# A two-stage graph network: the second pass' first product begins inside the first pass

**Trace summary.** How to read it: one execution, slowest core, us unless ns; L and a number is a source line. 1 busy time by engine, 2 the same in 40 slices (tenths; PEclk the granted TensorE clock), 3 DMA queues, 4 the chain that set the end, 5 groups by cost and what they waited for, 6 DMA issues and landing times.

```text
span 1362.6 us, 37086 instructions
## 1 busy us (share of the span) xinstructions
PE 1211.1 (89%) x12679; PEld 1061.0 (78%) x12679; DVE 919.2 (67%) x3252; ACT 578.7 (42%) x1324; POOL 982.2 (72%) x988
## 2 busy tenths in 40 slices
PE   5347999999999999994999999999995799999995
PEld 2346878878878888884999999999994577777774
DVE  8886777778778777874346756665554476777674
ACT  6847666566656665661133223143110232222221
POOL 9877777777777777774776766776775577777772
PEclk9956999999999999996899999999996699999997
DMA  5336666766676667668788788798787247655632
GB/s 144 96 113 183 194 212 216 221 202 208 196 217 199 194 193 211 202 195 255 218 255 261 195 260 258 197 266 255 205 257 179 72 108 165 150 123 130 147 96 55
DMA packets 259735, 255.64 MB, mean 188 GB/s; under 512 B 135605, under 2 KB 216298, under 8 KB 258647
## 3 DMA queue, kind: packets, MB, share of 16 engines
q1 hardware_dynamic: 219351, 170.82, 42.9%
q0 software_dynamic: 40192, 82.37, 22.5%
HBM read 179.85 MB, written 73.22 MB: 186 GB/s over the span
## 4 chain that ended last, share of the span: by engine, by line
PE 40%; POOL 23%; issue 13%; ACT 10%; ACTq 6%; DVE 4%; DMA 2%; SPq 1%; POOLq 0%; DVEq 0%
PE ps_product L2197 24%; POOL ring_parts L1116 19%; ACT adjacency L1268 8%; PE ps_banks L2151 6%; ACTq L1254 3%; PE ps_banks L2133 3%; PE ps_pack L2169 3%; ACTq L1305 2%; PE ps_pack L2170 2%; ACT packed_T L1318 1%; DMA ring_parts<-node_table,src_idx 1%; POOL test_flags L1072 1%; POOL violations L1073 1%; PE ps_pack L2179 1%; DVE code_onehot L1676 1%
## 5 line engine op out<-in xcount | busy, mean ns | idle before, releaser
L2197 PE MATMUL ps_product<-adjacency,table_parts 128*128 128x224 bf16 x4998 | 551.6, 260 | 0.4 <-DVE acc L1708 0.3
L2197 PEld LDWEIGHTS ps_product<-adjacency,table_parts 128*128 128x128 bf16 x4998 | 470.9, 99 | 2.3 <-DVE acc L1708 0.7
L1268 ACT CAST adjacency<-ps_banks 128x500 f32 (+1 forms) x532 | 339.7, 639 | 308.6 <-PE ps_banks L2151 218.7
L1116 POOL DMA_INDIRECT ring_parts<-node_table,src_idx x356 | 352.7, 991 | 151.5 <-issue 111.3
L1116 POOL DMA_INDIRECT ring_parts<-node_table_parts,src_idx x356 | 365.2, 1026 | 116.3 <-issue 105.8
L1116 POOL DMA_INDIRECT ring_parts<-node_table,packed_src x216 | 206.6, 956 | 87.1 <-issue 63.8
L2151 PE MATMUL ps_banks<-code_onehot,lo_onehot 128*128 128x400 bf16 (+2 forms) x1577 | 218.5, 259 | 34.4 <-ACT adjacency L1268 31.3
L1676 DVE TENSOR_SCALAR code_onehot<-code_iota,code_T 128x550 bf16<-128x550 bf16 x532 | 185.8, 374 | 47.5 <-PE ps_banks L2151 44.9
L2151 PEld LDWEIGHTS ps_banks<-code_onehot,lo_onehot 128*128 128x128 bf16 x1577 | 143.8, 116 | 95.0 <-issue 36.0
L1318 ACT COPY packed_T<-ps_pack 67x96 f32 x346 | 81.3, 235 | 185.1 <-PE ps_pack L2170 162.4
L2169 PE MATMUL ps_pack<-pack_onehot,edge_in 128*67 128x96 f32 x692 | 112.9, 260 | 11.3 <-ACT packed_T L1318 7.5
(11 more groups left out here) (301 smaller groups left out, 1562.4 us busy)
## 6 DMA issues: line engine op xcount, KB each, us to landing
kept_tiles<-adjacency SPq DMA_DIRECT2D x105, 406.0 KB
adjacency<-kept_tiles SPq DMA_DIRECT2D x105, 406.0 KB
edge_in<-in_edge_attr_dram SPq DMA_DIRECT2D x207, 128.0 KB
packed_attr<-packed_T SPq DMA_DIRECT2D x8, 864.0 KB, 6.8
adjacency<-packed_attr SPq DMA_DIRECT2D x6, 1152.0 KB, 9.6
ring_parts<-node_table,src_idx POOLq DMA_INDIRECT x356
ring_parts<-node_table_parts,src_idx POOLq DMA_INDIRECT x356
node_table_parts<-table_parts SPq DMA_DIRECT2D x7, 672.0 KB
```

The source lines that it names most:

```text
L1116: gps.indirect_dma_start(to, None, rows, bass.IndirectOffsetOnAxis(index, 0)).then_inc(gathered[s], 16)
L1268: nc.scalar.copy(adjacency[:, b, :, bass.ds(at, n)], count_columns(m, 0, n).rearrange("p n b -> p b n")).then_inc(chunk_copied, 1)
L2197: product = mm(ps_product[:, 0:USED], table_parts[:, k, part, :], adjacency[:, buffer_of(c, tile), k, 0:USED], start=(k == 0 and part == 0 ...
```

**Timings so far.**

| | before |
|---|---|
| time, median of 3 (lowest to highest) | 1370.1 us (1367.29 to 1375.4) |
| time of the profiled execution | 1364.33 us |
| its span | 1362.6 us |
| PE busy | 1211.1 us (89%) |
| PE weight loads busy | 1061.0 us (78%) |
| POOL busy | 982.2 us (72%) |
| DVE busy | 919.2 us (67%) |
| ACT busy | 578.7 us (42%) |
| DMA traffic | 255.64 MB, mean 188 GB/s |
| mean granted PE clock | 0.939 of full speed |

**Computes.**

```python
h = relu(layernorm(x))
for W, b in ((W1, b1), (W2, b2)):            # stage 0: two graph convolutions
    h = h @ W
    norm = dinv[src] * dinv[dst]             # dinv = 1/sqrt(degree), self loops counted
    h = segment_sum(h[src] * norm[:, None], dst, n) + b
x = x + h
h = relu(layernorm(x))                       # stage 1: filtered convolution
C = 0.5 * (cos(edge_weight * pi / 5) + 1) * (edge_weight < 5)
Wf = (silu(edge_attr @ mlp_w1 + mlp_b1) @ mlp_w2 + mlp_b2) * C[:, None]
agg = segment_sum((h @ lin1_w)[src] * Wf, dst, n) / max(count, 1)[:, None]
x = x + silu(agg @ lin2_w + lin2_b) @ lin_w + lin_b
```

**Change tried.** Six of the seven parts (42 of 49 blocks) of pass 2's product over tile 0 are issued in pass 1: 28 blocks in its last 4 slots, 14 between the five packs that stand between the passes. Slot 0 of pass 2 holds the last 7 blocks. The other 18 products are spread over slots 1 to 69 (before, 19 products over slots 0 to 67). For this the table parts are loaded one a slot in the last six slots of pass 1's last product, each as that product has used it, instead of six at once after it; and the first kept tile of pass 2 is loaded, two parts a slot, in pass 1's last slots instead of at the start of pass 2. The attributes of pass 3 lie in six pieces of 3 groups instead of two of 9, in as much space; the first two pieces are loaded in pass 2's last two slots.

```diff
-FIRST_PRODUCT = 0
+EARLY_SLOTS, EARLY_BLOCKS = 4, 28
-REST_SLOTS = 7
+REST_SLOTS = 5
-PIECE = 9
+PIECE, PIECES = 3, 6
...
+        early = [(0, k) for k in range((PARTS - 1) * BP)]
+        for i, part in enumerate(spread(EARLY_BLOCKS, EARLY_SLOTS)):
+            plan.early[slots - EARLY_SLOTS + i] = early[part.start:part.stop]
+        plan.early[slots] = early[EARLY_BLOCKS:]
...
-        at = [FIRST_PRODUCT + (slots - REST_SLOTS) * order // TILES for order in range(TILES + 1)]
+        at = [0] + [1 + (slots - REST_SLOTS - 1) * order // (TILES - 1) for order in range(TILES)]
         for order, tile in enumerate(plan.tiles):
-            place_product(plan, order, at[order], at[order + 1] - at[order])
+            if order:
+                place_product(plan, order, at[order], at[order + 1] - at[order])
+            else:
+                plan.products[0] = [(0, k) for k in range((PARTS - 1) * BP, NB)]
+                plan.adds[1] = 0
...
+    TABLE_SLOT = max(PLAN[1].adds) - LAST_PRODUCT + 1
...
-                sp.wait_ge(part_used[1], PARTS * len(KEPT))
+                sp.wait_ge(part_used[1], PARTS * (len(KEPT) - 1) + i + 1)
...
-                    wait(sp, hidden_done, PIECE * (i - 1))
+                    wait(sp, hidden_done, PIECE * (i - PIECES + 1))
...
-                        for i in range(PARTS):
-                            load_tile(LOADED[0], i)
+                        load_tile(LOADED[0], PARTS - 1)
...
-                        if c == 1 and n == max(plan.adds):
-                            for i in range(PARTS - 1):
-                                load_table(i)
+                        if c == 1 and 0 <= n - TABLE_SLOT < PARTS - 1:
+                            load_table(n - TABLE_SLOT)
+                        if c == 1 and n in plan.early:
+                            turn = n - min(plan.early)
+                            for i in range(2 * turn, min(2 * turn + 2, PARTS - 1)):
+                                load_tile(LOADED[0], i)
...
-                        if c == 2 and n == SLOT_COUNT[2] - REST_SLOTS + 2:
+                        if c == 2 and n == SLOT_COUNT[2] - REST_SLOTS + 1:
                             sp.wait_ge(part_used[2], PARTS * TILES)
                             late_params()
-                            for i in range(2):
-                                load_piece(i)
+                        if c == 2 and n in (SLOT_COUNT[2] - 2, SLOT_COUNT[2] - 1):
+                            load_piece(n - SLOT_COUNT[2] + 2)
...
-                    if h % PIECE == 2 and h > PIECE:
-                        load_piece(h // PIECE + 1)
+                    if h % PIECE == 0:
+                        load_piece(h // PIECE + 2)
...
+                    if c == 2 and order == 0:
+                        pe.wait_ge(tile_added[1], len(KEPT))
...
+                        for piece in plan.early.get(n, []):
+                            multiply(2, *piece)
                         nodes_at(n)
...
-                        for batch in batches(plan.packs.get(last, [])):
+                        between, pieces = batches(plan.packs.get(last, [])), plan.early[last]
+                        for batch, share in zip(between, spread(len(pieces), len(between))):
                             for q in batch:
                                 pack(q, batch)
+                            for piece in pieces[share.start:share.stop]:
+                                multiply(2, *piece)
```

More of the change, by code:

```diff
@@ L83 @@
     loads: dict = field(default_factory=dict)
+    early: dict = field(default_factory=dict)
     packs: dict = field(default_factory=dict)
@@ L185, in first_pass @@
         add_slots = {KEPT[order]: s for s, order in plan.adds.items()}
+        early = [(0, k) for k in range((PARTS - 1) * BP)]
+        for i, part in enumerate(spread(EARLY_BLOCKS, EARLY_SLOTS)):
+            plan.early[slots - EARLY_SLOTS + i] = early[part.start:part.stop]
+        plan.early[slots] = early[EARLY_BLOCKS:]
+        assert max(plan.adds) < slots - EARLY_SLOTS + 1 and 0 in LATE_TILES
         update_slots(plan, last_group, add_slots, 1, slots - 1)
@@ L378, in gnn_kernel @@
         table_parts = sb("table_parts", [P, NB, 3, F], BF16)
-        attr_pieces = adjacency[0:R].rearrange("r s b n -> r (s b n)").bitcast(F32)[:, 0:2 * PIECE * GROUP].rearrange(
-            "r (s e) -> r s e", s=2)
+        attr_pieces = adjacency[0:R].rearrange("r s b n -> r (s b n)").bitcast(F32)[:, 0:PIECES * PIECE * GROUP].rearrange(
+            "r (s e) -> r s e", s=PIECES)
         acc = sb("acc", [P, ACC])
@@ L577, in gnn_kernel @@
         held = sem("held")
-        piece_loaded = [sem(f"piece_loaded_{b}") for b in range(2)]
+        piece_loaded = [sem(f"piece_loaded_{b}") for b in range(PIECES)]
         edge_turned = sem("edge_turned")
@@ L868, in load_tile @@
                 else:
+                    sp.wait_ge(part_used[1], PARTS * len(KEPT))
+                    for b in range(2):
+                        sp.wait_ge(tile_kept[b], 16 * PARTS * len([t for t in range(len(KEPT)) if t % 2 == b]))
                     sp.wait_ge(seventh_loaded[i], table_loaded(i))
@@ L895, in load_piece @@
                 if i < PG // PIECE:
-                    wait(sp, hidden_done, PIECE * (i - 1))
+                    wait(sp, hidden_done, PIECE * (i - PIECES + 1))
                     wait_runs_stored(min(PT - 1, (i + 1) * PIECE * CHUNKS - 1) // CAP)
-                    sp.dma_start(attr_pieces[:, i % 2, :],
+                    sp.dma_start(attr_pieces[:, i % PIECES, :],
                                  packed_attr[:, i * PIECE * GROUP:(i + 1) * PIECE * GROUP]
-                                 ).then_inc(piece_loaded[i % 2], 16)
+                                 ).then_inc(piece_loaded[i % PIECES], 16)
             def stores_at(c, n):
@@ L918, in fast_path @@
                     if c == 2:
-                        sp.wait_ge(part_used[1], PARTS * len(KEPT))
-                        for b in range(2):
-                            sp.wait_ge(tile_kept[b], 16 * PARTS * len([t for t in range(len(KEPT)) if t % 2 == b]))
                         wait_stored(sp, 2)
@@ L2326, in hidden @@
                     if at == 0:
-                        pe.wait_ge(piece_loaded[piece % 2], 16 * (piece // 2 + 1))
+                        pe.wait_ge(piece_loaded[piece % PIECES], 16 * (piece // PIECES + 1))
                     wait(pe, hidden_ready, h - 1)
-                    mm(hidden_bank(h), mlp_w1_sb[:], attr_pieces[:, piece % 2, at * GROUP:(at + 1) * GROUP],
+                    mm(hidden_bank(h), mlp_w1_sb[:], attr_pieces[:, piece % PIECES, at * GROUP:(at + 1) * GROUP],
                        start=True, stop=True).then_inc(hidden_done, 1)
```

**Estimate beforehand.** PE was taken to bound pass 2 until its last slots, then POOL's pace; 17.8 + 2 + 5 - 2, about 23 us off 1370.1, gives 1347, stated as 1348 us, range 1337 to 1360.

**Outcome.** Change in run time: -1.1%.

The changed kernel takes 1356.84 us (median of 4 runs, 1351.14 to 1360.95) against 1370.11 us (median of 4, 1367.29 to 1375.4): a ratio of 0.9893, 95% interval [0.986, 0.9927]. That is 13.3 us less by the medians, inside the forecast range, and some 9 us short of the 22 us forecast. By the interval the gain is 10 to 19 us, so the direction and the range held, but the forecast gain itself was too large.

A forecast was written before the change was run, and what follows sets the result against it.

The forecast's parts named there:

- Pass 2, forecast 17.8 us: Pass 2 up to slot 61: 62 fewer blocks of three product matmuls at 0.096 us on PE, 17.8 us less.
- The end of pass 1, forecast 2 us back: End of pass 1: spreading the six table loads frees SyncE's queue for the last row store, 2 us back.
- The last gather of pass 2, forecast 5 us back: End of pass 2: last gather, taking 11.13 us behind two 9-group attribute loads, gains 5 us with 3-group pieces.
- One more row in the tail, forecast cost 2 us: End of pass 2: last product ends two slots later, leaving one more row block to the tail, costing 2 us.
- Pass 3, forecast unchanged: Pass 3: stays as it is, with no gain or cost in the sum.
- The strongest way to a slower time: Moved loads delay gathers and row stores; pass 2 starts over 20 us later: about 1378 us; slower by over 0.5%: 0.03.

**Why the prediction was right, and which of its terms were not.**

The main cause of the shorter time is product matmuls taken out of slots of pass 2 in which PE is the bound. Pass 2's gathers, from the first to the first of its last slot, took 404.6 us before and 387.8 us after, 16.8 us less. Of the other stretches only one was shorter, the last 13 slots of pass 1, by 1.2 us, and that is within what traces of unchanged code differ by. Two runs show which part does it. With the early loads and small attribute pieces kept but all products back in their old slots, the stretch took 404.4 us and the kernel 1368.38 us, as before. With the 42 early blocks put in and the other products still ending in slot 67, it took 394.2 us and the kernel 1359.87 us.

- **Pass 2, forecast 17.8 us.** The step counted 62 fewer blocks of product by slot 61, about where POOL's own pace takes over from PE as the bound, at three matmuls of 0.096 us each. It measured 16.8 us and was right, and so was its reason: PE bounds that part of the pass. It splits nearly as counted: 24 blocks from two more slots alone gave 7.7 us (counted 7), and the early product with the old end of the products gave 10.4 us (counted 11). With the early product and one added slot, though, the stretch was as short (387.7 us) as with two, where 391 had been counted.
- **The end of pass 1, forecast 2 us back.** Wrong in sign. From the last gather of pass 1 to the first of pass 2 it took 16.6 us before and 19.1 after. The forecast charged "little" for the early blocks because PE mostly waits there. PE does wait, and 35 of the blocks cost nothing that shows in that gap or in the slots ahead of it, but the other 7 stand on its queue between the landing of the last gather and the row steps that the next pass' table needs, and at the low clock they took 4.1 us, 3.2 of them after the row steps' input was ready. With those 7 blocks moved behind the row steps the gap was 16.3 us. The freed SyncE queue gave nothing that the gap shows: with the loads spread out and no early product it took 16.1 and 16.6 us, as before (16.6 and 15.6 in two traces). The six table loads were on the path before, but took under 1 us of it: from PE's sum over the last gathered slot to the next gather it was 8.9 and 8.3 us before, and 8.1 us with the loads spread out. And the last gather landed no earlier: PE began its sum 7.7 and 7.3 us after its issue beside the table loads, 8.0 and 8.5 us beside the tile loads. In the changed kernel these tile loads, placed two a slot, were all six issued by SyncE within 3.4 us, from 624.60 us on, around the issue of the last gather at 627.32 us.
- **The last gather of pass 2, forecast 5 us back.** The forecast took a piece of 11.13 us on the chain of waits for the landing of the last gather. It was another one: that gather was issued at 1041.69 us; the last one was issued at 1046.69 us, and PE's sum over its slot began at 1054.51 us on the chain, under 8 us later. The pieces of three groups, loaded one in each of the last two slots, did help: with them and the old product slots, the gap from the last gather of pass 2 to the first of pass 3 fell from 17.5 to 13.7 us, 3.8 us.
- **One more row in the tail, forecast cost 2 us.** The sign was right and the size too small by a factor of two to three. With three rows the gap is 18.6 to 19.6 us, with two 13.7 to 14.2: 4.4 to 5.9 us. Some 3 us are the third row on DVE, PE and the stores. From the sum over the last slot to the next gather it took 1065.72 - 1055.86 = 9.9 us with two rows and 1063.41 - 1050.28 = 13.1 us with three. The other 2.6 us are the last gather's landing, 6.4 instead of 3.8 us. What holds it up was not isolated, but the traces of the six kernels with small pieces put it in order. Where SyncE issued the first of the two attribute loads (384 KB each) 6.4, 5.5 or 5.3 us before the last gather, PE began that gather's sum 3.9 us after its issue; at 4.5 us it was 5.4, at 3.2 us 6.1, and at 2.0 us 6.5. The last three are also the ones with three rows, whose SyncE queue has one more 64 KB row load there, and no run moves the one without the other. The added slots of product gave 7 us in pass 2 and paid nearly all of it back here: without an early product they moved the kernel from 1368.38 to 1367.3 us.
- **Pass 3, forecast unchanged.** 276.1 and 277.5 us, and 277.9 us in a second trace of the kernel before: no difference. But from the last gather to the end of the span it took 21.6 and 22.2 us in the two traces of the kernel before and 24.0 to 24.5 us in all six with the small pieces. The chain is the same up to the last operation on DVE. The 2 us lie on SyncE, between its last wait and the branch that ends its program: 1362.13 to 1362.17 us before, 1356.32 to 1358.48 us after, and 2.1 to 2.3 us in all six. Their cause is open.

Added up, the gain of 17 us in pass 2 is real and the other terms, forecast to bring 5 us together, cost about 6 in these two traces: 2.5 at the end of pass 1, 1.8 after pass 2, 2 at the end. That leaves about 10 to 11 us, and the interval of the measured ratio reaches from 10 to 19 us. The spans of the two first traces differ by only 3.7 us because pass 1, where no instruction of the first 90 slots differs, took 6.7 us longer in the trace of the changed kernel (559.9 against 553.2 us). The same slots took 556.5 us in another trace of the kernel before.

The strongest way to a slower time, loads in the last slots of pass 1 that delay the start of pass 2 by 20 us, did not come: DMA share rose there (1.08 between 600 and 620 us, where it was 0.56 before; before, the loads came in the next 20 us, at 0.82), and the last gather still landed after 8 us.

**What to carry to other kernels.**

Work moved out of a stretch that one engine bounds came back nearly one for one in that stretch (16.8 of 17.8 us here), and a count of the moved instructions at the trace's own price gave it within 1.2 us in four kernels and about 3 us off in a fifth. The whole gains less, by what the new places of that work cost (here it gained 13.3 us). The idle time that takes the work in is not free by itself: look for the one chain that ends it, and put the moved work behind that chain's last step on the engine's queue, at the price of the clock granted there. A schedule stretched into the last slots is paid for with what its end releases; count the rows or tiles that fall into the serial tail before and after.

**What the runs showed of the hardware that was not expected.**

- The last gather of a pass took very different times to land, with what else was being moved beside it: about 3.8 us in the gap after pass 2 where the first 384 KB attribute load had been issued over 5 us earlier (DMA share 0.56 to 0.62 meanwhile), 6.0 and 6.4 us where it had been issued 3.2 and 2.0 us earlier (0.78 and 0.80), and 7.3 to 8.5 us at the end of pass 1 beside the table or the tile loads (0.94 to 1.06). Six tile loads of 406 KB held it up no less than six table loads of 672 KB.
- The same 21 matmuls took 2.18 us one slot before a wait of 3.5 us for a gather and 4.11 us after it, as the granted clock went from 0.98 to 0.50 in these windows, that is from the level of 2.4 GHz to that of 1.2 GHz.
- The Trainium skill, in "TensorE: Matmul & The Clock Gate", section "The mechanism", says that matmuls start and end strictly in the order of issue. The trace agrees as to the start: the row step L2223 began at 640.01 us, behind the product ahead of it on the queue, although DVE had finished its input (z_T) at 636.84 us.
- The first 90 slots of pass 1, the same instructions each time, took 553.2 to 559.9 us in eight traces. A difference of 5 us between single traces of this kernel means nothing until the stretch that carries it is named.
